# Feed-forward phases: the output bias by matmuls of ones, the normalisation split over ScalarE, GpSimd and VectorE

### What is the reference?

```python
def _L0_ffn_ref(x, w1, b1, w2, b2):
    w1_q = absmean_quant(w1)          # -1, 0 or 1; w1 is 1024 x 256
    w2_q = absmean_quant(w2)          # w2 is 256 x 1024
    h = jnp.einsum('bsd,fd->bsf', x, w1_q) + b1
    h = jax.nn.gelu(h, approximate=False)
    return jnp.einsum('bsf,df->bsd', h, w2_q) + b2

x = x + 0.5 * _L0_ffn_ref(_layernorm(x), ...)
x = x + _L0_attn_ref(_layernorm(x), ...)
x = x + 0.5 * _L0_ffn_ref(_layernorm(x), ...)
# two mixture-of-experts layers and a retention layer follow
```

### Which lines change?

The halved output bias is no longer added to `x` by GpSimd. It is split into three bfloat16 parts that lie in rows 0, 32 and 64 of a 96-row tile of zeros, and two matmuls with ones put it into the accumulators of each group before the down matmuls. The cast of the normalised rows goes from VectorE to ScalarE, at the start of step 3. Their remainder goes to GpSimd in the first phase and stays on VectorE, in step 4, in the second. VectorE's pieces now come after its GELU remainder of a step, the copies of the transposes among them, and the statistics are done one step ahead of the group; GpSimd's root stands at step 0 instead of 2.

```diff
+            link = linker(pool, pchain)
+            link(nc.gpsimd.memset(m.b2p[:], 0.0))
+            nc.gpsimd.memset(m.onesb[:], 1.0)
             pool.wait_ge(var.sem, 1)
-            refine_root(nc, linker(pool, pchain), m.var[:, 0:GT], m.rstd[:, 0:GT], m.nt[:, 0:GT]).then_inc(rstd.sem, 1)
+            refine_root(nc, link, m.var[:, 0:GT], m.rstd[:, 0:GT], m.nt[:, 0:GT]).then_inc(rstd.sem, 1)
+            pool.wait_ge(loaded.sem, loaded.at(80))
+            half, rest = b2[:, 0], b2[:, 1]
+            link(nc.gpsimd.tensor_scalar(half, half, 0.5, None, ALU.mult))
+            link(nc.gpsimd.tensor_copy(b2r[:, 0], half))
+            link(nc.gpsimd.tensor_tensor(rest, half, b2r[:, 0], ALU.subtract))
+            link(nc.gpsimd.tensor_copy(b2r[:, 1], rest))
+            link(nc.gpsimd.tensor_tensor(rest, rest, b2r[:, 1], ALU.subtract))
+            nc.gpsimd.tensor_copy(m.b2p[0:1], b2r[0:1, 0])
+            nc.gpsimd.tensor_copy(m.b2p[32:33], b2r[32:33, 1])
+            link(nc.gpsimd.tensor_copy(m.b2p[64:65], rest[64:65]))
...
-            def bias(g):
-                pool.wait_ge(normed.sem, normed.at(g + 1))
-                xg = m.x[:, g * GT:(g + 1) * GT, :]
-                nc.gpsimd.tensor_tensor(xg, xg, m.b2h[:, None, :].broadcast_to([P, GT, D]), ALU.add).then_inc(biased.sem, 1)
+            def low(g):
+                pool.wait_ge(yhigh.sem, yhigh.at(g + 1))
+                if g >= 1:
+                    pool.wait_ge(tdone.sem, tdone.at(2 * g))
+                nc.gpsimd.tensor_tensor(yp[:, 1], y[:], yp[:, 0], ALU.subtract).then_inc(ylow.sem, 1)
             if not begun:
                 root(0)
-            bias(0)
+            if not experts:
+                low(0)
             for n in range(steps):
                 g, f = divmod(n, NF)
-                if g + 1 < NG and f == 2:
+                if g + 1 < NG and f == 0:
                     root(g + 1)
-                if g + 1 < NG and f == 4:
-                    bias(g + 1)
+                if g + 1 < NG and f == 3 and not experts:
+                    low(g + 1)
...
-                if f == 0 and g >= 2:
-                    pe.wait_ge(added.sem, added.at(g - 1))
+                if f == 0:
+                    if g >= 2:
+                        pe.wait_ge(added.sem, added.at(g - 1))
+                    for j in range(GT // 2):
+                        pe.matmul(ps[:, 2 + 2 * (g % 2) + j, :], m.onesb[:], m.b2p[:, None, :].broadcast_to([BIAS_ROWS, 2, D]),
+                                  start=True, stop=False, skip_group_check=True)
                 for i in range(GT):
                     acc = ps[:, 2 + 2 * (g % 2) + i // 2, (i % 2) * D:(i % 2 + 1) * D]
                     for part in range(2):
                         last = pe.matmul(acc, gp[:, n % 4, part, i * P:(i + 1) * P], m.w2qT[:, f, :],
-                                         start=(f == 0 and part == 0 and i % 2 == 0),
-                                         stop=(f == NF - 1 and part == 1), skip_group_check=True)
+                                         start=False, stop=(f == NF - 1 and part == 1), skip_group_check=True)
...
+            def y_high(g):
+                act.wait_ge(normed.sem, normed.at(g + 1))
+                if g >= 1:
+                    act.wait_ge(tdone.sem, tdone.at(2 * g))
+                nc.scalar.copy(yp[:, 0], y[:]).then_inc(yhigh.sem, 1)
+            y_high(0)
             for n in range(steps):
-                f = n % NF
+                g, f = divmod(n, NF)
+                if f == 3 and g + 1 < NG:
+                    y_high(g + 1)
...
                 def scaled():
                     if g >= 1:
-                        dve.wait_ge(split.sem, split.at(2 * g))
+                        dve.wait_ge(ylow.sem, ylow.at(g))
                     dve.wait_ge(rstd.sem, rstd.at(g + 1))
-                    ins = apply()
-                    ins.then_inc(normed.sem, 1)
-                    dve.wait_ge(normed.sem, normed.at(g + 1))
-
-                def high():
+                    apply().then_inc(normed.sem, 1)
+
+                def low():
+                    dve.wait_ge(yhigh.sem, yhigh.at(g + 1))
                     if g >= 1:
                         dve.wait_ge(tdone.sem, tdone.at(2 * g))
-                    nc.vector.tensor_copy(yp[:, 0], y[:]).then_inc(split.sem, 1)
-                    dve.wait_ge(split.sem, split.at(2 * g + 1))
-
-                def low():
-                    nc.vector.tensor_tensor(yp[:, 1], y[:], yp[:, 0], ALU.subtract).then_inc(split.sem, 1)
-                return first, variances, scaled, high, low
+                    nc.vector.tensor_tensor(yp[:, 1], y[:], yp[:, 0], ALU.subtract).then_inc(ylow.sem, 1)
+                return [first, variances, scaled] + [low] * experts
...
-                dve.wait_ge(biased.sem, biased.at(g + 1))
...
-            AHEAD = (0, 1, 3, 4, 5)
+            AHEAD = (-1, 0, 2, 4)
 
             for step in norm(0)[2 if begun else 0:]:
                 step()
             copy_yT(0)
+            ahead = norm(1)
+            ahead[0]()
             for n in range(steps):
                 g, f = divmod(n, NF)
-                if g + 1 < NG:
-                    if f == 0:
-                        ahead = norm(g + 1)
-                    if f in AHEAD:
-                        ahead[AHEAD.index(f)]()
-                    if f == 6:
-                        copy_yT(g + 1)
-                if f == 2 and g >= 1:
-                    add_out(g - 1)
                 if not experts:
                     dve.wait_ge(hi.sem, hi.at(n + 1))
                     nc.vector.tensor_tensor(gp[:, n % 4, 1, :], g32[:, n % 2, :], gp[:, n % 4, 0, :],
                                             ALU.subtract).then_inc(lo.sem, 1)
+                if g + 1 < NG:
+                    if f in AHEAD[:len(ahead)]:
+                        ahead[AHEAD.index(f)]()
+                    if f == 6:
+                        copy_yT(g + 1)
+                    if f == NF - 1 and g + 2 < NG:
+                        ahead = norm(g + 2)
+                        ahead[0]()
+                if f == 3 and g >= 1:
+                    add_out(g - 1)
```

More of the change, by code:

```diff
@@ L56 @@
 STEP_BUFFERS = 3
+BIAS_ROWS = 96
 class Signal:
@@ L182, in quantize_phase @@
         thr = sb("threshold", [P, 4], F32)
+        b2 = sb("b2_half_and_rest", [P, 2, D], F32)
+        b2r = sb("b2_rounded", [P, 2, D], BF16)
         loaded, xs, later, cleared = sig("q_loaded"), sig("x_loaded"), sig("aw_loaded"), sig("q_cleared")
@@ L197, in _ @@
             sp.dma_start(m.b1T[:], a["L0_ffn_b1"].rearrange("(c p) -> p c", p=P), allow_slow_non_contiguous=True).then_inc(loaded.sem, 16)
-            sp.dma_start(m.b2h[:], a["L0_ffn_b2"].rearrange("(a d) -> a d", a=1).broadcast_to([P, D])).then_inc(loaded.sem, 16)
+            sp.dma_start(b2[:, 0], a["L0_ffn_b2"].rearrange("(a d) -> a d", a=1).broadcast_to([P, D])).then_inc(loaded.sem, 16)
             sp.wait_ge(xs.sem, 16)
@@ L262, in _ @@
             link(nc.vector.tensor_copy(m.ident16[:], m.ident[:]))
-            link(nc.vector.tensor_scalar(m.b2h[:], m.b2h[:], 0.5, None, ALU.mult))
             dve.wait_ge(total.sem, total.at(1))
@@ L305, in ffn_phase @@
         gp = sb("ffn_g_parts", [P, 4, 2, GW], F16)
-        split, tdone, tcopied = sig("ffn_y_split"), sig("ffn_transposed"), sig("ffn_yT_ready")
+        yhigh, ylow = sig("ffn_y_high"), sig("ffn_y_low")
+        tdone, tcopied = sig("ffn_transposed"), sig("ffn_yT_ready")
         var, rstd = sig("ffn_var_ready"), sig("ffn_rstd_ready")
-        normed, biased = sig("ffn_normed"), sig("ffn_bias_added")
+        normed = sig("ffn_normed")
         up, gelu, hi, lo = sig("ffn_up_done"), sig("ffn_gelu_done"), sig("ffn_hi_ready"), sig("ffn_lo_ready")
@@ L382, in transposes @@
             def transposes(g):
-                for part in range(2):
-                    pe.wait_ge(split.sem, split.at(2 * g + part + 1))
+                for part, ready in enumerate((yhigh, ylow)):
+                    pe.wait_ge(ready.sem, ready.at(g + 1))
                     if 2 * g + part > 0:
@@ L535, in _ @@
                 nc.vector.tensor_copy(m.eb12[:], ps[:, 7, 0:2 * NE * KH].rearrange("p (n e c) -> p e n c", n=2, e=NE))
-        for s, n in ((split, 2 * NG), (tdone, 2 * NG), (tcopied, 2 * NG), (normed, NG), (var, NG), (rstd, NG), (biased, NG), (up, steps),
+        for s, n in ((yhigh, NG), (ylow, NG), (tdone, 2 * NG), (tcopied, 2 * NG), (normed, NG), (var, NG), (rstd, NG), (up, steps),
                      (gelu, steps), (hi, steps), (lo, steps), (down, steps), (added, NG), (chain, chain.links), (pchain, pchain.links)):
@@ L2004, in macaron @@
             sb = buffers(nc, inner)
-            m.b2h = sb("ffn_b2_half", [P, D], F32)
+            m.b2p = sb("ffn_b2_parts", [BIAS_ROWS, D], BF16)
+            m.onesb = sb("ones_bf16", [BIAS_ROWS, P], BF16)
             m.b1T = sb("ffn_b1T", [P, NF], F32)
```

### What did one profiled run look like?

How to read it: one execution, slowest core, us unless ns; L and a number is a source line. 1 busy time by engine, 2 the same in 40 slices (tenths; PEclk the granted TensorE clock), 3 DMA queues, 4 the chain that set the end, 5 groups by cost and what they waited for, 6 DMA issues and landing times. The chain is left out here.

```text
span 1579.7 us, 32733 instructions
## 1 busy us (share of the span) xinstructions
PE 1201.6 (76%) x11892; PEld 831.8 (53%) x11892; DVE 1161.8 (74%) x2338; ACT 671.2 (42%) x1532; POOL 566.8 (36%) x759
## 2 busy tenths in 40 slices
PE   2786659999998765538999993888888328999991
PEld 1453424444443533327988881444444228888881
DVE  7656766777772578777888774999899576788774
ACT  1452115666667365525555551111111124565550
POOL 6313410000000266413444442565657412544440
PEclk9997889999999887859999996999999658999996
DMA  4001840343300144312111113101110011111115
GB/s 148 1 1 40 132 109 10 52 56 47 42 2 1 58 134 137 104 54 65 47 40 45 41 41 117 41 27 37 31 34 14 16 59 47 44 43 43 43 41 170
DMA packets 63555, 87.58 MB, mean 55 GB/s; under 512 B 10658, under 2 KB 43490, under 8 KB 63330
## 3 DMA queue, kind: packets, MB, share of 16 engines
q1 hardware_dynamic: 53794, 63.77, 16.2%
q0 software_dynamic: 7488, 20.46, 4.1%
q10 hardware_dynamic: 2176, 2.10, 0.4%
HBM read 63.29 MB, written 22.81 MB: 55 GB/s over the span
## 5 line engine op out<-in xcount | busy, mean ns | idle before, releaser
L1432 ACT ACTIVATE ex_gelu<-ps,ex_biases 128x128 f32<-128x128 f32 x624 | 178.4, 369 | 202.5 <-PE ps L1389 202.5
L838 DVE TENSOR_REDUCE at_max_pieces<-ps 128x1 f32<-128x512 f32 (+3 forms) x384 | 189.9, 550 | 65.6 <-PE ps L686 50.3
L1389 PE MATMUL ps<-ex_gelu_parts,ex_weights 128*128 128x128 f16 x3744 | 223.2, 220 | 0.0
L820 ACT ACTIVATE expert_weights<-ps 128x512 f32<-128x512 f32 (+3 forms) x384 | 173.1, 491 | 114.1 <-PE ps L699 75.6
L1389 PEld LDWEIGHTS ps<-ex_gelu_parts,ex_weights 128*128 128x128 f16 x3744 | 213.5, 98 | 0.0
L1467 DVE COPY ex_weights<-expert_weights 128x2048 f16 (+1 forms) x234 | 199.8, 881 | 0.7 <-issue 0.7
L1365 POOL DMA_INDIRECT moe_out<-ex_out,slot_outputs x78 | 88.9, 1140 | 238.1 <-DVE ex_out L1502 238.1
L1359 POOL DMA_INDIRECT ex_rows<-moe_rows,slot_tokens x78 | 129.9, 1665 | 96.7 <-POOLq L1054 59.7
L150 POOL TENSOR_TENSOR newton<-rstd 128x4 f32<-128x4 f32 x36 | 10.5, 293 | 385.9 <-DVE rstd L144 383.9
L683 PE MATMUL ps<-expert_weights 96*128 96x512 bf16 (+3 forms) x384 | 117.9, 337 | 23.3 <-DVE at_max_pieces L838 16.0
L1389 PE MATMUL ps<-ex_yT,ex_weights 128*128 128x128 f16 x1872 | 121.2, 223 | 15.9 <-DVE ex_yT L1477 15.5
(11 more groups left out here) (249 smaller groups left out, 2198.6 us busy)
## 6 DMA issues: line engine op xcount, KB each, us to landing
ew_raw<-in_L_ffn_W SPq DMA_DIRECT2D x32, 512.0 KB, 3.7
expert_weights<-qk_parts SPq DMA_DIRECT2D x96, 128.0 KB, 6.8
qk_parts<-pr_parts SPq DMA_DIRECT2D x16, 384.0 KB, 2.5
moe_rows<-rt_rows SPq DMA_DIRECT2D x8, 512.0 KB, 3.0
re_expert_rows<-moe_out SPq DMA_DIRECT2D x16, 256.0 KB, 2.7
re_rotation<-in_c_rotation SPq DMA_DIRECT2D x16, 256.0 KB, 2.6
co_rows<-moe_out SPq DMA_DIRECT2D x16, 256.0 KB, 4.8
w_natural<-in_L_ffn_w SPq DMA_DIRECT2D x2, 1024.0 KB, 7.8
```

What stands on the lines that cost most here:

```text
L820: nc.scalar.activation(E[:, (s * NU + u) % 2, hh, j * P:GW], ps[:, SB + n % NSB, j * P:GW], ACT.Exp, scale=HD ** -0.5).then_inc(ex.sem, 1)
L838: nc.vector.tensor_reduce(mx[:, s % 2, hh * BT + i, bk:bk + 1], ps[:, max_bank(c), 0:width(pieces[n])], AX.X, ALU.max).then_inc(mxd.sem, 1)
L1389: last = pe.matmul(bank[:, mo * P:(mo + 1) * P], w[:, pw, k, mo * P:(mo + 1) * P], act[:, pa, k, :], start=(k == 0 and n == 0), stop=(k == ...
L1432: last = nc.scalar.activation(g32[:, n, c, :], bank[:, c * P:(c + 1) * P], ACT.Gelu, bias=bb[:, par, n, c:c + 1], scale=scale)
```

### How long did it take before?

| What | Before |
|---|---|
| median of 3 runs | 1577.99 us (1577.02 to 1582.92) |
| span of the profiled execution | 1579.7 us |
| TensorE busy | 1201.6 us, 76% |
| VectorE busy | 1161.8 us, 74% |
| ScalarE busy | 671.2 us, 42% |
| GpSimd busy | 566.8 us, 36% |
| first feed-forward phase, first to last matmul or so | 37 to 118 us |
| second feed-forward phase | 548 to 657 us |
| first phase, a step between group changes | 1.74 us (GELUs start at 62.20 and 63.94 us) |
| GELU of one step, ScalarE | 0.69 us |
| cast of the GELU to its high part, ScalarE | 0.62 us |
| remainder of the GELU, VectorE, first phase | 0.69 us |
| remainder of the GELU, GpSimd, second phase | 1.16 us, up to 2.13 us |
| eight transposes of one part at full clock | 0.62 us |
| copy of one transposed part, VectorE | 0.69 us |

### Faster or slower?

Change in run time: -0.66%.

The changed kernel took 1569.36 us (median of 4 runs, 1568.16 to 1574.35) beside 1578.51 us for the kernel before (4 runs). The ratio is 0.9934, with a 95% interval of 0.9912 to 0.9956: faster, by about 0.7% (0.4 to 0.9% by the interval). The profiled executions were 1579.7 us before and 1572.4 us after; that of the changed kernel was the slowest of its four. Each kernel has one profile, and executions of the same kernel spread over 4 to 10 us, so a difference of a few us between two profiles is not sure.

The account below looks back on a forecast made before the run. TensorE was taken to pace the first phase (1.74 us a step), ScalarE the second (2.19 us). Second phase and start 13 us shorter, first 1 us longer: 12 us gained, 1566 us, range 1554 to 1577.

Parts of the forecast that it names:

- Second phase, forecast 13 us shorter with its start: Second feed-forward phase: bias gone, cast on ScalarE; 4 to 5 us shorter at each of three group changes, plus start.
- ones matmuls: Both feed-forward phases: bias matmuls add 2 matmuls a group, about 2 us in each phase.
- the cast of the normalised rows on ScalarE at step 3, ahead of a GELU: First phase: ScalarE waits for scaled rows, then casts; delay near 4.8 us, leaving 2.4 us of TensorE idle time.
- the copies of the transposes behind the GELU remainder: First phase: the copy now comes after its step's GELU remainder, leaving TensorE idle for about 2.1 us.
- the sum of the first phase: First phase: idle time much like before, plus about 2 us of ones matmuls; counted as 1 us longer.
- The two new waits: First phase group change: TensorE idle 2.4 us from ScalarE's late cast and 2.1 us for the copy, together 4.5 us.
- The half clock: First phase: TensorE runs at half clock for some steps after a group change's wait; may go or stay, no size given.

Follow-up runs that it names:

- bias by matmuls alone: Kernel before with only the bias by matmuls of ones, no bias add on GpSimd, normalisation pieces where they were: 1558.31 us, ratio 0.9852.
- moved pieces alone: Changed kernel with the bias added by GpSimd again and no matmuls of ones: 1578.39 us, ratio 0.9979 to the kernel before.

### Why was the prediction right in sum and wrong in a step?

The prediction was 1566 us, in a range of 1554 to 1577, from 13 us gained in the second feed-forward phase and 1 us lost in the first. Measured were 1569.36 us, 9.2 us less than the kernel before.

**The main cause of the measured outcome.** The two phases that the change touches nearly cancel. The second got 13.7 us shorter (106.9 to 93.2 us) and its start 1.7 us, the first 13.3 us longer (75.4 to 88.7 us): together 2.1 us of the 7.3 us between the two profiled executions. The other 5.2 us lie in code that was not changed. The gain of the second phase comes from both parts of the change: the bias by matmuls alone took 6.7 us from it, the moved pieces alone 9.4 us. The loss of the first comes from the moved pieces alone: with them and the old bias add that phase took 88.1 us, and with the bias by matmuls and the old pieces 65.0 us, in a kernel of 1558.31 us.

**Luck in the number.** That the time fell well inside the range is in part luck. The forecast for the touched code was 12 us gained; the profiles show 2.1 us there. Taken alone, that would have put the kernel near 1576 us, at the upper end of the range, and not over 0.5% faster.

**Second phase, forecast 13 us shorter with its start: the size right, the path only in part.** It was 13.7 us and 1.7 us for the start, 15.4 us in all. Removed were a bias add of 3.40 us on GpSimd beside a cast of 2.85 us on VectorE; the cast on ScalarE was put at 1.2 us and took 1.05 us. TensorE's waits for the transposed rows of the next group fell from 22.7 to 8.7 us, as forecast. The forecast also had GpSimd's remainders of the GELU queue behind the bias add, and that did not get better: TensorE's waits for them went from 12.0 to 16.0 us, as the root (the inverse square root, twelve small operations on GpSimd) still stands ahead of them. Not in the forecast was the clock: the mean granted clock rose from 0.82 to 0.90 and made the same matmuls 6.2 us shorter. With 11.1 us less idle time and 3.7 us for the ones matmuls this makes 13.6 us.

**First phase, the cast of the normalised rows on ScalarE at step 3, ahead of a GELU: the mechanism right.** ScalarE's delay was put at 4.8 us and TensorE's idle time at 2.4 us. ScalarE stood 4.27 us and cast for 1.04 us, and TensorE stood 2.55 us. With the cast moved to step 5 the phase took 12.4 us less.

**First phase, the copies of the transposes behind the GELU remainder: the mechanism right.** Put at 2.1 us of idle time for TensorE, measured 2.40 us (the kernel before has 2.53 us there). With the copies moved ahead the phase took 8.2 us less.

**The step that failed: the sum of the first phase.** The two new waits were put together at 4.5 us a group change, as much as the idle time of the kernel before, the half clock was left open ("may go or stay"), and the phase was counted as 1 us longer. It was 13.3 us. Three things were under it. The idle time at a change was 18.2 / 3 = 6.1 us, not 4.5 us: TensorE waited about 1.1 us more for VectorE's GELU remainder, which took 1.48 us instead of 0.69 us beside GpSimd's new remainder of 2.13 us. The half clock did not stay as it was: the mean granted clock of the phase fell from 0.93 to 0.85, which made the same matmuls about 6 us longer. And the ones matmuls took 2.4 us; the forecast named about 2 us for them in each phase but did not carry that into its sum, as 1 us for a first phase with unchanged idle time is less than this term alone. Against 13.5 us of idle time before, this makes 4.7 + 6 + 2.4 = 13 us.

What GpSimd's new remainder costs was not tested by itself. With the cast at step 5 and the copies ahead, the phase took 68.1 us and still had it beside VectorE's work; with the bias by matmuls and the old pieces it took 65.0 us.

The same step left out that the bias add alone cost the first phase much of its time: taking it away without the moves was worth 10.4 us. It stood beside VectorE's cast, which took 2.85 us there and 0.69 us without it. Once the add is gone, VectorE can keep its cast and the phase has no use for the moved pieces.

**The attention between the phases**, not forecast and not changed, was 4.3 us shorter in the profiled run. In its stage of projections and first scores, the time from the first transposes to the last projection was 86.0 us before, 83.5 us after, and 80.8 to 86.7 us in the other five kernels. From the last remainder of the first phase to the scaling of the second, the kernel before has 421.4 us and the six others 414.1 to 418.0 us, all with the same code there. No run tells what moves it, and it stays open. The measured ratio contains it.

### What carries over to other kernels?

When a change takes one operation away and moves others to make room, ask of each stage whether the moves are still needed once the first is gone: here the removal alone was worth 10.4 us in the first phase, and the moves on top of it made that phase 23.7 us longer (65.0 to 88.7 us). In the second phase the same moves on top of the removal took off another 7.0 us (100.2 to 93.2 us), so they might be kept there alone; no run did that. A piece given to an engine that feeds the bottleneck costs its wait and not only its length: place it at the step at which its input has long been ready. Price idle time of TensorE together with the clock of the matmuls behind it; in the first phase the clock cost about 6 us and the added idle time 4.7 us.

### What did the runs show of the hardware?

Two operations on VectorE that started while one on GpSimd ran ended only after it. The cast of 128x1024 took 0.69 us alone and 2.85 us beside the bias add, and in the kernel before it ended 0.55 us after the add (67.70 + 2.86 against 68.26 + 2.85 us). The GELU remainder went from 0.69 to 1.48 us and ended 0.54 us after GpSimd's. The Trainium skill, in "SBUF — State Buffer", section "Who interferes with whom", says of VectorE's 2-port modes, which a cast can enter, that whoever issues first gets the shared pair of ports for the whole instruction and the other blocks. The rows of the cast agree with it.

TensorE's clock was lower where it stood idle more, though not in strict order. Mean granted clock (in parts of full speed) and idle time in the first phase were:

| Kernel | Clock | TensorE idle, us |
|---|---|---|
| bias by matmuls alone | 1.00 | 6.5 |
| changed, cast at step 5 and copies first | 0.98 | 8.2 |
| changed, cast at step 5 | 0.91 | 12.5 |
| changed, copies first | 0.88 | 12.8 |
| before | 0.93 | 13.5 |
| changed | 0.85 | 18.2 |
| moved pieces alone | 0.85 | 19.5 |
